# An eight-block attention pipeline: output lag of two blocks, patch embeddings made up front

## What was changed

All engines' step lists now run from block 0 on, with two drain steps. PE embeds blocks 0 to 4 ahead of the loop, with 26 dummy transposes between them in place of 30 later; DVE reads each out, sums it and centres blocks 0 and 1 there, and rounds off the projections' bias rows only after that. Blocks 5, 6 and 7 are embedded in steps 0, 0 and 1. Token transposes write to the bank of the transposed exponentials (B_EQT). A block's query transposes move one step later, its output two steps after its projection; queries' sums, reciprocals and the scaling of the output follow. ACT's expert-weight copies are spread over steps 2 to 6.

```diff
-        STEPS = range(-2, NH - 1)
+        STEPS = range(0, NH + 2)
 # DVE
-            for s in STEPS:
-                at_block(queries_max, s)
-                at_block(keys_max_of_h, s)
-                at_block(queries_minus_max, s)
-                at_block(keys_max, s)
+            for g in range(5):
+                embed(g)
+                if g % 2 == 0:
+                    sum1(g // 2)
+                    if g < 4:
+                        mean1(g // 2)
+                else:
+                    squares_sum(g // 2)
+                    variance(g // 2)
+            dve.wait_ge(bias_rounded, 2)
+            nc.vector.scalar_tensor_tensor(out=bias_rows[:], ...).then_inc(biasr_ready, 1)
+            for s in range(NH):
+                queries_max(s)
+                at_block(queries_sum, s - 2)
+                keys_max_of_h(s)
+                at_block(queries_inverse, s - 2)
+                at_block(mean1, s + 2)
+                queries_minus_max(s)
+                if s < 2:
+                    embed(5 + 2 * s)
+                at_block(attended, s - 2)
+                keys_max(s)
+                keys_diagonal(s)
+                at_block(squares_sum, s + 2)
+                at_block(variance, s + 2)
                 at_block(keys_inverse, s - 1)
-                at_block(keys_diagonal, s)
-                at_block(embed, s + 2)
-                at_block(sum1, s + 2)
-                at_block(keys_minus_max, s)
-                at_block(mean1, s + 2)
-                at_block(queries_sum, s)
-                at_block(attended, s - 1)
-                at_block(squares_sum, s + 2)
-                at_block(queries_inverse, s)
-                at_block(variance, s + 2)
+                keys_minus_max(s)
+                if s == 0:
+                    embed(6)
+                at_block(sum1, s + 3)
 # PE, transpose_tokens and transpose_queries
-                pe.wait_ge(h_ready, min(g + 2, NH))
-                if g:
-                    pe.wait_ge(xnt_ready, g)
+                if g >= 2:
+                    pe.wait_ge(eqt_ready, g - 1)
-                    mm = nc.tensor.transpose(ps[:, B_EMB, b * P:(b + 1) * P], ...)
+                    mm = nc.tensor.transpose(ps[:, B_EQT, b * P:(b + 1) * P], ...)
-                if g:
+                pe.wait_ge(xnt_ready, min(g + 2, NH))
+                if g == LAST:
                     pe.wait_ge(eqt_ready, g)
 # PE, the loop
+            for g in range(4):
+                embed(g)
+                keep_clock(6 if g < 3 else 8, B_CTX)
+            transpose_tokens(0)
+            embed(4)
+            pe.wait_ge(biasr_ready, 1)
+            pe.wait_ge(zeroed, 10)
             for s in STEPS:
-                if s == 0:
-                    pe.wait_ge(biasr_ready, 1)
-                    pe.wait_ge(zeroed, 10)
                 at_block(project_queries, s)
                 at_block(project_keys, s)
-                at_block(context, s - 1)
+                at_block(transpose_queries, s - 1)
+                at_block(attend, s - 2)
+                if s < 2:
+                    embed(5 + 2 * s)
                 at_block(keys_max, s)
-                at_block(embed, s + 2)
-                if s == -1:
-                    keep_clock(30, B_CTX)
                 at_block(project_values, s)
-                at_block(keys_max_spread, s)
                 at_block(transpose_tokens, s + 1)
-                at_block(attend, s - 1)
-                at_block(transpose_queries, s)
+                if s == 0:
+                    embed(6)
+                at_block(context, s - 1)
+                at_block(keys_max_spread, s)
 # ACT, the loop
-                at_block(context_scaled, s - 1)
                 at_block(exp_queries, s)
-                at_block(keys_max_copy, s)
-                at_block(values, s)
-                at_block(tokens1, s + 1)
                 at_block(squares1, s + 2)
+                at_block(tokens1, s + 1)
+                at_block(values, s)
+                at_block(keys_max_copy, s)
+                at_block(context_scaled, s - 1)
                 at_block(exp_keys, s)
                 at_block(queries_copy, s)
 # POOL, the loop
+            for g in range(2):
+                normalise1(g)
+            centre1(2)
+            values_bias(0)
             for s in STEPS:
-                at_block(centre1, s + 2)
-                at_block(values_bias, s)
                 at_block(normalise1, s + 2)
+                at_block(centre1, s + 3)
+                at_block(values_bias, s + 1)
```

More of the change, by code:

```diff
@@ L349, in normalise1 @@
                     .then_inc(xn_ready, 1)
+            for g in range(2):
+                normalise1(g)
+            centre1(2)
+            values_bias(0)
             for s in STEPS:
-                at_block(centre1, s + 2)
-                at_block(values_bias, s)
                 at_block(normalise1, s + 2)
-            values_bias(LAST)
+                at_block(centre1, s + 3)
+                at_block(values_bias, s + 1)
             pool.wait_ge(rounded, 6)
@@ L415, in tokens1 @@
                 act.wait_ge(xnt_ps, g + 1)
-                nc.scalar.activation(xnt[:, g].rearrange("k b c -> k (b c)"), ps[:, B_EMB, :], ACT.Copy)\
+                nc.scalar.activation(xnt[:, g].rearrange("k b c -> k (b c)"), ps[:, B_EQT, :], ACT.Copy)\
                     .then_inc(xnt_ready, 1)
@@ L449, in queries_copy @@
                     .then_inc(eqt_ready, 1)
+            squares1(0)
+            squares1(1)
+            tokens1(0)
             for s in STEPS:
-                at_block(context_scaled, s - 1)
-                at_block(exp_queries, s)
-                at_block(keys_max_copy, s)
-                at_block(values, s)
-                at_block(tokens1, s + 1)
-                at_block(squares1, s + 2)
+                at_block(exp_queries, s)
+                at_block(squares1, s + 2)
+                at_block(tokens1, s + 1)
+                at_block(values, s)
+                at_block(keys_max_copy, s)
+                at_block(context_scaled, s - 1)
                 at_block(exp_keys, s)
                 at_block(queries_copy, s)
-                if s == 3:
+                if s == 2:
                     act.wait_ge(ld_ffn, 16 * 14)
                     nc.scalar.activation(w1_hh[:], w1_raw[:], ACT.Copy).then_inc(rounded, 1)
+                if s == 3:
                     nc.scalar.activation(aug_round[:], aug_raw[:], ACT.Copy).then_inc(rounded, 1)
                 if s == 4:
-                    nc.scalar.activation(aug_part[:], aug_raw[:], ACT.Copy, scale=coef[:, 0:1]).then_inc(rounded, 1)
                     nc.scalar.activation(b2_round[:], b2_raw[:], ACT.Copy).then_inc(rounded, 1)
                     nc.scalar.activation(wg_hl[:, 0:NX], wg_raw[:], ACT.Copy).then_inc(rounded, 1)
+                if s == 5:
+                    nc.scalar.activation(aug_part[:], aug_raw[:], ACT.Copy, scale=coef[:, 0:1]).then_inc(rounded, 1)
+                if s == 6:
                     act.wait_ge(rounded, 2)
@@ L471, in _ @@
                         .then_inc(rounded, 1)
[L473 to L479, removed]
             def squares(u, p):
@@ L658, in _ @@
             dve.wait_ge(posb_ready, 1)
-            for s in STEPS:
-                at_block(queries_max, s)
-                at_block(keys_max_of_h, s)
-                at_block(queries_minus_max, s)
-                at_block(keys_max, s)
-                at_block(keys_inverse, s - 1)
-                at_block(keys_diagonal, s)
-                at_block(embed, s + 2)
-                at_block(sum1, s + 2)
-                at_block(keys_minus_max, s)
-                at_block(mean1, s + 2)
-                at_block(queries_sum, s)
-                at_block(attended, s - 1)
-                at_block(squares_sum, s + 2)
-                at_block(queries_inverse, s)
-                at_block(variance, s + 2)
[L675 to L680, removed]
+            for g in range(5):
[7 more added lines that the diff above has]
+                    variance(g // 2)
@@ new lines, in _ @@
+            dve.wait_ge(bias_rounded, 2)
+            nc.vector.scalar_tensor_tensor(out=bias_rows[:], in0=bias_round[:].bitcast(F32),
+                                           scalar=bias_coef[:, 1:2], in1=bias_part[:],
+                                           op0=ALU.mult, op1=ALU.add).then_inc(biasr_ready, 1)
+            for s in range(NH):
[12 more added lines that the diff above has]
+                at_block(variance, s + 2)
+                at_block(keys_inverse, s - 1)
+                keys_minus_max(s)
+                if s == 0:
+                    embed(6)
+                at_block(sum1, s + 3)
@@ L681, in _ @@
                 if s == 6:
-                    dve.wait_ge(rounded, 5)
+                    dve.wait_ge(rounded, 4)
                     nc.vector.tensor_copy(b2_aug[:, 0:E], b2_round[:, 0:E].bitcast(F32)).then_inc(ffn_w_ready, 1)
@@ L688, in _ @@
```

(40 more changed lines are left out.)

## The program it belongs to

```python
h = patches @ W.T + b + pos_embed                  # 8 images, 1024 patches, 64 channels
xn = layernorm(h)
q, k, v = heads(xn @ Wq.T + bq), heads(xn @ Wk.T + bk), heads(xn @ Wv.T + bv)   # 8 heads
q = softmax(q, axis=-1) * sqrt(d); k = softmax(k, axis=-2)
h = h + einsum('bhnd,bhde->bhne', q, einsum('bhnd,bhne->bhde', k, v))
xn = layernorm(h); mask = one_hot(top_k(xn @ Wg + bg, 2)).sum(-2)
h = h + einsum('ted,te->td', gelu(xn @ W1 + b1) @ W2 + b2, mask)
```

## The kernel as it stood

| what | value |
|---|---|
| time, median of 3 runs (267.08 to 271.46) | 267.11 us |
| profiled execution: time; span | 268.54 us; 266.7 us |
| PE busy over the span | 247.6 us, 93% |
| DVE busy over the span | 178.5 us, 67% |
| ACT; POOL busy over the span | 143.5 us, 54%; 82.8 us, 31% |
| attention stage, first embedding to first output rows for the experts | 16.8 to 90.3 us |

### Profiler output for the unedited kernel

One profiled execution on the slowest core, in us unless ns is written; L12 is line 12 of the kernel. 1 busy time (PEld: TensorE's weight loads), 2 busy tenths in 40 slices (PEclk: granted clock), 3 DMA queues, 4 the chain that ended last, 5 costly groups with the idle time before them and its releaser, 6 DMA issues.

```text
span 266.7 us, 5027 instructions
## 1 busy us (share of the span) xinstructions
PE 247.6 (93%) x1566; PEld 159.4 (60%) x1566; DVE 178.5 (67%) x537; ACT 143.5 (54%) x265; POOL 82.8 (31%) x98
## 2 busy tenths in 40 slices
PE   6866899999999968999999999999999999999993
PEld 6755889999988857445445445444444454454440
DVE  1674578989978576776686686676676676665222
ACT  1322145657954523656656657647647647646540
POOL 8214466565563451223023123113113113110000
PEclk9999799999999988999999999999999999999999
DMA  7992011111180000000000000000000000000101
GB/s 149 240 177 80 0 42 41 42 41 42 39 288 32 0 2 1 1 0 22 20 0 20 20 0 20 20 0 20 20 0 20 20 0 20 20 1 20 23 0 39
DMA packets 18959, 10.25 MB, mean 38 GB/s; under 512 B 11950, under 2 KB 17710, under 8 KB 18816
## 3 DMA queue, kind: packets, MB, share of 16 engines
q1 hardware_dynamic: 16704, 8.88, 13.5%
q10 hardware_dynamic: 2112, 1.05, 1.9%
q0 software_dynamic: 128, 0.13, 0.3%
HBM read 5.86 MB, written 4.19 MB: 38 GB/s over the span
## 4 chain that ended last, share of the span: by engine, by line
PE 65%; DVE 16%; POOL 5%; ACT 4%; issue 4%; DMA 4%; ACTq 1%; DVEq 0%; POOLq 0%
PE ps L1000 24%; PE ps L992 13%; PE ps L993 11%; DMA x_sb<-in_x_dram 4%; PE ps L1012 4%; PE ps L977 3%; POOL xc L328 2%; PE ps L970 2%; DVE s L581 2%; DVE kdiag L617 2%; ACT x_sb L412 2%; DVE qmax L593 2%; PE ps L819 2%; DVE s L566 2%; DVE h_sb L559 1%
## 5 line engine op out<-in xcount | busy, mean ns | idle before, releaser
L503 ACT ACTIVATE hid<-ps 128x1024 f32<-128x1024 f32 x64 | 65.6, 1024 | 48.5 <-PE ps L993 47.2
L1000 PE MATMUL ps<-hid,w_sb 128*64 128x512 f32 x256 | 69.0, 618 | 0.1
L992 PE MATMUL ps<-xhl,w_hh 128*128 128x512 f32 x128 | 56.4, 440 | 1.3 <-ACT xm L493 1.3
L993 PE MATMUL ps<-xm,w_aug 82*128 82x512 f32 x128 | 50.5, 395 | 0.0
L363 POOL TENSOR_TENSOR rstd<-var,minus_half 128x4 f32<-128x4 f32 x16 | 16.1, 1009 | 108.6 <-DVE var L719 103.4
L992 PEld LDWEIGHTS ps<-xhl,w_hh 128*128 128x128 f32 x128 | 24.3, 190 | 19.0 <-ACT hid L503 13.0
L1000 PEld LDWEIGHTS ps<-hid,w_sb 128*64 128x64 f32 x256 | 12.7, 134 | 23.7 <-issue 22.7
L871 PEld LDWEIGHTS ps<-w_bd,x_pt 128*128 128x128 f32 x192 | 26.0, 201 | 0.7
L871 PE MATMUL ps<-w_bd,x_pt 128*128 128x128 f32 x192 | 26.5, 283 | 0.0
L993 PEld LDWEIGHTS ps<-xm,w_aug 82*128 82x128 f32 x128 | 24.5, 191 | 2.8
L493 ACT ACTIVATE xm<-ps 18x128 fp32r<-18x128 f32 x64 | 17.1, 268 | 13.9 <-PE ps L983 13.3
(11 more groups left out here) (112 smaller groups left out, 391.9 us busy)
## 6 DMA issues: line engine op xcount, KB each, us to landing
residual_by_patch<-h_sb SPq DMA_DIRECT2D x8, 256.0 KB, 2.0
h<-residual_by_patch SPq DMA_DIRECT2D x1, 2048.0 KB, 7.6
out_dram<-xc SPq DMA_DIRECT2D x16, 128.0 KB, 2.0
x_sb<-in_x_dram ACTq DMA_DIRECT2D x4, 256.0 KB, 7.0
x_sb<-in_x_dram SPq DMA_DIRECT2D x4, 256.0 KB, 8.5
w_raw<-in_L_ffn_W_dram SPq DMA_DIRECT2D x2, 256.0 KB
posb<-in_L_tok_pos_embed_dram SPq DMA_DIRECT2D x1, 256.0 KB, 9.9
aug_raw<-in_L_ffn_W_dram SPq DMA_DIRECT2D x1, 256.0 KB
```

The costliest lines, as they stand in the source:

```text
L503: nc.scalar.activation(hid[:, pair % 2], ps[:, at:at + 2, :], ACT.Gelu).then_inc(hid_ready, 1)
L992: nc.tensor.matmul(ps[:, bank, :], w1_hh[:, e, :], xhl[p][:], start=True, stop=False)
L993: mm = nc.tensor.matmul(ps[:, bank, :], w_aug[:, e * HID:(e + 1) * HID], xm[p][:], start=False, stop=True)
L1000: mm = nc.tensor.matmul(ps[k * E:(k + 1) * E, B_DOWN, :], w2_sb[:, 2 * pair + k, :], hid[:, pair % 2, k, :], start=False, stop=(pair == 3) ...
```

## Forecast, written ahead of the run

The prediction took PE to bound the attention stage, with a loop through PE, DVE and ACT holding lightened steps near 7.0 us. Savings of 3.6 + 0.9 - 1.0 = 3.5 us gave 263.6 us, 8 in 10 between 260.8 and 266.8.

## On the chip

New time over old: 0.9865, so faster.

The changed kernel takes 264.69 us (median of 20 runs, 262.92 to 268.62), the kernel before 267.88 us in 20 runs beside them. The ratio is 0.9865 (95% interval 0.9835 to 0.9895): 1.35% faster, at 267.11 us worth 3.6 us. Single executions of one kernel differ by up to 5.7 us, the longer ones with a lower mean granted clock (0.999 down to 0.971 for the changed kernel), so times are compared by this ratio. The two profiled executions differ by more, 268.54 against 263.23 us, because PE's clock fell in the first of them and not in the second at the head of the untouched expert stage.

A forecast was written before the change was run, and what follows sets the result against it.

The forecast's parts named there:

- the 3.6 us that it took from the steps: Attention, blocks 2 to 7: each saves some 0.6 us as embeddings move into PE's earlier waiting time, 3.6 us together.
- only a danger: Attention steps: in-order ACT and DVE wait on other blocks' lagged work, step stays 7.6 us, about 269 us; no chance given.
- PE is the limit of a settled step: Settled attention block: PE busy 7.62 of 7.62 us at clock 1.00, no idle gap; DVE close behind at 6.95 us.
- an embedding is worth 0.89 us there: Attention steps: one embedding costs PE 0.89 us from start to start; three more of them move to the front.
- 6.73 us as the floor: Late attention block: PE work left without its embedding, 7.62 - 0.89 = 6.73 us.
- I don't expect all of that: Late attention steps: the full fall to 6.73 us is not reached; about 7.0 us per step is estimated.
- the loop through PE, DVE and ACT: Attention step: keys, their maximum, then the subtraction freeing the bank for the next keys; about 7.0 us per step.
- the late bias rows: Front: bias rows wait behind the fifth embedding's readout and a sum; first projection near 28.5 us, not 26.51.
- the clock that pays for them: Front: clock was 0.80 before; if the better filled front keeps it up, this nearly pays for the delay.
- 1 us was put down as lost: Front of attention: net loss from the later first projection, put at 1 us.
- the drain: Last attention steps: 0.9 us saved, with less for DVE and block 6's output no longer ahead of the first output rows.
- the sum, 3.5 us forecast: Whole change, acting on attention alone: 3.6 + 0.9 - 1.0 = 3.5 us saved, giving 263.6 us.

## Afterwards

### Why the prediction came out right in size, with its shares wrong

**The main cause.** The attention stage, up to the first DVE operation of the expert stage, ends 3.72 us sooner (86.92 against 90.64 us), and 3.49 us of that lie in steps 2 to 5. They lose an embedding and fall from 7.62 us to between 6.70 and 6.81, because the new step lists let PE run without waiting. (The new lists, called the lag of two for short, are a block's output a step later, its first sum a step earlier, and a new order on each engine.) Neither part does this alone. With five embeddings up front and the old lists these steps took 7.29 to 7.41 us; with the new lists and an embedding left in them, 7.60 to 7.67 us.

Followed one part at a time by the end of the stage: with only the front's clock held up, by 14 more dummy transposes, it ended 1.45 us sooner (89.19). The two parts together took another 4.52 us (84.67). Of these, the embeddings without the new lists gave 0.62 us (88.57), and the new lists with one embedding more up front 2.62 us (86.57), of which 0.91 us lies in the step that this embedding left. Rounding off the bias rows late, as the change does, gave back 2.25 us (86.92). The forecast credited the embeddings with all of the 3.6 us that it took from the steps, and for the steps it saw in the lag only a danger. Which part of the new lists does it no run took apart.

**Right: PE is the limit of a settled step, and an embedding is worth 0.89 us there.** The forecast set 6.73 us as the floor and expected about 7.0. Measured were 6.70 to 6.81 us: steps 2 to 6 of the changed kernel are filled by PE almost without a gap, 33.79 us against 37.66. With the new lists a step with an embedding took 7.60 us and one without 6.71, the 0.89 us of the forecast.

**Wrong: what the embeddings alone can do.** The step that failed is "I don't expect all of that": the forecast took the loop through PE, DVE and ACT as a loss of 0.3 us per step with the change made, where it is a matter of the step lists. With embeddings up front and the old lag of one, a loop held PE up (7.01 us busy of 7.32): from the sum of squares through the keys' maximum and its subtraction, as the forecast had it, but then on through the mean, POOL's centring and ACT's squares, which it didn't name. It takes 7.30 us. With the lag of two the steps took 6.71 us, and 7.60 us where an embedding was left in, and PE was busy throughout in either case. The lag does nothing for a step that PE fills (7.62 against 7.60), but it lets a lighter step reach PE's floor. The two parts need each other: three embeddings more up front gained 0.62 us at the end of the stage with the old lag (89.19 to 88.57), and two more gained 1.90 us with the new one (86.57 to 84.67).

**Right: the late bias rows, and the clock that pays for them.** The forecast had the first projection near 28.5 us in place of 26.51, and said that a filled front may hold the clock. (Its 21.7 us for the bias rows before is where they start; they end at 22.07.) The projection came at 28.97 us, after 2.13 us in which PE waited for the bias rows. Half a microsecond of that is the operation itself: late, beside a multiplication of POOL (27.73 to 28.77 us), it took 0.84 us, and early 0.34 us. With the bias rows alone put back early the stage ended 2.25 us sooner and the kernel took 262.63 us in place of 264.69. The clock went from 0.59 to 1.00 between 26.5 and 30.7 us, and step 0 from 8.69 to 6.11 us, so that at the end of step 0 the front had lost nothing (35.08 against 35.20 us), where 1 us was put down as lost. In the kernel before, the clock alone, held by 14 more dummies, took step 0 to 7.08 us; the rest came with the new lists, in which PE doesn't wait in step 0. Taking the 26 dummies out of the changed kernel lowered the clock in the front (0.74, 0.90 and 0.71 in three stretches from 20 to 35.2 us), and the stage ended 1.81 us later. The Trainium skill, "TensorE: Matmul & The Clock Gate", Part 1, "What's actually happening", states that the default is the throttled level and that activity releases it. This case agrees in so far as more work on PE kept the clock up: with the 14 more dummies the first bias matmul of step 0 took 0.47 us in place of 0.76.

**Wrong in sign: the drain.** The forecast gave the last steps 0.9 us, since DVE has less to do there and block 6's output no longer stands between the last context and the first output rows. The drain, from the last block's first projection to the expert stage, grew from 9.92 to 11.34 us. Block 6's output did leave its place, but block 5's output and the transposes of block 6's queries now stand ahead of the last keys' maximum: its transpose starts 3.73 us after the last block's first projection (75.58 to 79.31), against 2.32 us before (80.72 to 83.04). The difference, 1.41 us, is the growth. And the output that left had covered a wait: PE now stands idle for 0.99 us between the last context and the last output, while ACT copies that context, where before it formed block 6's output, so that the way from the last context's end to the expert stage is only some 0.2 us shorter. A lag moves work from the filling of a pipeline to its draining; the filling got shorter by more.

So the sum, 3.5 us forecast and 3.72 us measured in the stage, stood on errors that cancel, and that it came so near is luck: steps 1 to 6 gave 5.0 us where 3.6 was expected of six blocks, the front lost nothing where 1.0 was, and the drain cost 1.4 where 0.9 was to be won. The 3.6 us was also counted wrong. It takes 0.6 us from each of six blocks, but only four steps, 2 to 5, lose an embedding. Step 6 had none before (7.18 us, now 6.80), and step 1 still has one and gained 1.15 us mostly because the first output, 0.89 us of PE from start to start, moved out of it. The whole kernel's median, 264.69 us against a forecast of 263.6, is 1.1 us higher; 0.77 of that is the kernel before, which took 267.88 us in the 20 runs beside it and not 267.11.

### What to carry to other kernels

In a pipeline written by hand ask two things of each step: what the fullest engine needs, and how long the round trips inside one step are. Moving work off the full engine shows only down to the longer of the two (7.3 us here, not 6.73), and step lists that loosen the round trip show only where the engine isn't full already; so each may look almost worthless alone. And whatever is moved to the front must not stand ahead of a small operation that the first step waits for.

### What the runs showed of the hardware that was not expected

Some DVE operations stretch while POOL multiplies on large tiles. The changed kernel's mean, 128x8, takes 0.16 us in step 0, where POOL is idle, and 0.65 to 0.78 us in later steps. From DVE's timeline of the changed kernel:

```profile
...
32.13 0.16 DVE L577 TENSOR_SCALAR mean<-s 128x8 f32<-128x8 f32 x1
...
51.95 0.74 DVE L577 TENSOR_SCALAR mean<-s 128x8 f32<-128x8 f32 x1
...
```

And POOL's, around the second of these:

```profile
...
51.63 1.04 POOL L346 TENSOR_TENSOR xc<-xc,rstd 128x512 f32<-128x512 f32 x1
52.78 1.05 POOL L328 TENSOR_TENSOR xc<-h_sb,mean 128x512 f32<-128x512 f32 x1
...
```

The mean ends at 52.69 us, just after POOL's multiplication (52.67). The late bias rows stretch in the same way, 0.84 us against 0.34. With the old lag and five embeddings up front it is the 64x64 product on the way from the keys' maximum back to PE that is caught so (0.71 us, against 0.25 us in the changed kernel, where it falls clear of POOL's multiplication), and PE waits some 0.23 us for it in a settled step. Not every operation stretches: a reduction of 128x512 that overlaps the same multiplication (51.25 us, the keys' maximum) takes its usual 0.68 us, and a reciprocal of 128x8 (51.85 us) 0.19. The Trainium skill, "GPSIMD Engine Reference", section "1. Specifications", lists POOL's SBUF interfaces as shared with VectorE, with contention for DVE instructions in a 2-port mode or with two SBUF inputs. The times agree with sharing, but no run here took POOL's work away to prove it.

PE's clock stayed at 1.00 after 2.13 us of idle time up to 28.97 us in the changed kernel, while in the kernel before it fell (0.59 from 26.5 to 30.7 us) after idle times of 1.80 and 0.78 us close together. How much idle time it bears can't be read off one gap.
